# Graph network on one core: block offsets read eight at a time, node rows made in two wide products

**Profiler page.** One profiled execution on the slowest core, in us unless ns is written; L12 is line 12 of the kernel. 1 busy time (PEld: TensorE's weight loads), 2 busy tenths in 40 slices (PEclk: granted clock), 3 DMA queues, 4 the chain that ended last, 5 costly groups with the idle time before them and its releaser, 6 DMA issues. The chain is left out here.

```text
span 3132.5 us, 64320 instructions
## 1 busy us (share of the span) xinstructions
PE 2678.8 (86%) x11384; PEld 1581.5 (50%) x11384; DVE 2602.7 (83%) x6057; ACT 1717.4 (55%) x5224; POOL 1719.8 (55%) x1675
## 2 busy tenths in 40 slices
PE   3479899989998988897777876999999999999986
PEld 1235454445545444585566653444444444444446
DVE  6079999999999998626867745999999999999975
ACT  3433333333333333222333335888888888888854
POOL 0067777777777777201000005777777777777730
PEclk9999999999999999856999998999999999999995
DMA  9956666666666666402889994333333333333340
GB/s 243 316 99 100 99 101 96 99 97 97 99 99 97 99 99 94 36 1 62 224 216 222 225 225 113 88 88 88 87 88 88 87 88 88 87 88 88 87 39 26
DMA packets 628729, 349.82 MB, mean 112 GB/s; under 512 B 437796, under 2 KB 567491, under 8 KB 628282
## 3 DMA queue, kind: packets, MB, share of 16 engines
q0 software_dynamic: 85808, 191.51, 28.8%
q1 hardware_dynamic: 320800, 74.69, 14.8%
q10 hardware_dynamic: 222048, 82.76, 10.4%
HBM read 269.80 MB, written 138.18 MB: 130 GB/s over the span
## 5 line engine op out<-in xcount | busy, mean ns | idle before, releaser
L623 PE MATMUL pa<-msg,hot 128*125 128x449 f32 (+1 forms) x3328 | 1432.5, 574 | 159.3 <-DVE msg L1278 103.6
L575 POOL DMA_INDIRECT ring<-table,ring x832 | 849.4, 1021 | 385.4 <-issue 210.2
L623 PEld LDWEIGHTS pa<-msg,hot 128*125 128x125 f32 x3328 | 601.5, 191 | 809.5 <-issue 686.4
L912 ACT ACTIVATE gsh<-ring 128x160 f32<-128x160 f32 x832 | 287.9, 417 | 516.5 <-DMA ring<-table,ring 438.9
L1208 DVE TENSOR_TENSOR acc<-acc,pa 125x449 f32 (+1 forms) x832 | 525.0, 631 | 11.2 <-PE pa L623 10.9
L605 POOL DMA_INDIRECT ring<-rows,idx x416 | 427.1, 1027 | 188.2 <-issue 188.2
L605 POOL DMA_INDIRECT x_all<-rows,idx x416 | 428.1, 1029 | 126.7 <-issue 125.8
L623 PE MATMUL pw<-fc,hT 64*128 64x192 f32 (+1 forms) x3328 | 431.8, 358 | 0.0
L623 PE MATMUL pw<-x_all,hot 125*128 x1664 | 333.1, 331 | 89.9 <-issue 75.9
L922 ACT ACTIVATE gsh<-x_all 128x160 f32<-128x160 f32 x1248 | 408.4, 421 | 0.1
L922 ACT ACTIVATE gsh<-ring 128x160 f32<-128x160 f32 x1248 | 408.4, 420 | 0.0
(11 more groups left out here) (234 smaller groups left out, 3285.7 us busy)
## 6 DMA issues: line engine op xcount, KB each, us to landing
rows<-msg ACTq DMA_DIRECT2D x208, 320.0 KB, 5.4
keyb<-keyD SPq DMA_DIRECT2D x104, 256.0 KB, 4.7
ordE<-in_edge_attr POOLq DMA_DIRECT2D x1, 19880.0 KB, 120.4
rows<-ordE SPq DMA_DIRECT2D x208, 64.0 KB
rows<-ordE ACTq DMA_DIRECT2D x208, 64.0 KB
ring<-table,ring POOLq DMA_INDIRECT x832
ring<-ord SPq DMA_DIRECT2D x416, 16.0 KB
ring<-ordM SPq DMA_DIRECT2D x416, 10.0 KB
```

What stands on the lines that cost most here:

```text
L575: pool.indirect_dma_start(gath[:, u % SL, t * F:(t + 1) * F], None, table, bass.IndirectOffsetOnAxis(ap=src_t, axis=0)).then_inc(gathered[ ...
L623: return nc.tensor.matmul(o, l, r, start=start, stop=stop)
L912: last = nc.scalar.activation(x_sh0[:, b2, t, :], gath[:, u2 % SL, t * F:(t + 1) * F], ACT.Copy, scale=rowsM[:, u2, t * META:t * META + 1])
```

**Timings so far.**

| what | value |
|---|---|
| time, median of 3 runs | 3137.44 us (3129.27 to 3138.11) |
| profiled execution | 3134.2 us, span 3132.5 us |
| PE busy | 2678.8 us, 86% |
| PEld (weight loads) busy | 1581.5 us, 50% |
| DVE busy | 2602.7 us, 83% |
| ACT busy | 1717.4 us, 55% |
| POOL busy | 1719.8 us, 55% |

**Computes.**

```python
# layer 0: gathers by src, mean by dst
x = layernorm(x + L0(x, node_vec1, edge_attr_16, edge_attr_4, src, dst, ...))
# layer 1
s, v = x[:, :64], x[:, 64:].reshape(N, 32, 3)
skip_s = s @ W_skip0                                # 64 -> 96
skip_v = einsum('nmi,mk->nki', v, W_skip1)
s = s @ W_nl0                                       # 64 -> 64
v = einsum('nmi,mk->nki', v, W_nl1)
w = relu(edge_feature @ W_fc1) @ W_fc2
xs, xv = s[dst], v[dst]
tp = ...                                            # products of w, xs, xv and edge_attr
agg = segment_sum(tp, src, N) / 32
x = layernorm(x + gate(agg @ W_out + skip))
```

**Modification.** The weights of the scalar part are loaded with the skip columns first, so that the 64 input rows of the scalars make 96 skip columns and 64 node columns in one product, and the 96 input rows of the vectors make 96 node columns and 96 skip columns in a second one. The output lies in one row as skip, node, node, skip; the node columns 96 to 255 are copied as before, the skip columns as two pieces of 96 in one copy. In the pass the sequencer of TensorE loads eight block offsets every fourth step with one call, and uses them from registers.

```diff
-            sp.dma_start(node_s[1][:, 0:S], W_nl0).then_inc(s_w, 16)
-            sp.dma_start(node_s[1][:, S:S + 96], W_skip0).then_inc(s_w, 16)
+            sp.dma_start(node_s[1][:, 96:96 + S], W_nl0).then_inc(s_w, 16)
+            sp.dma_start(node_s[1][:, 0:96], W_skip0).then_inc(s_w, 16)
...
-        def node_columns(k):
-            w = node_s[k].shape[1]
-            return [(node_s[k][:, 0:S], 0, 0), (node_v[k][:, 0:96], 1, S),
-                    (node_s[k][:, S:w], 0, F), (node_v[k][:, 96:192], 1, F + w - S)]
...
-                    for n, (w, c, col) in enumerate(node_columns(k)):
-                        rws = S if c == 0 else 96
-                        last = mm(pa[0:BN, j % 2, col:col + w.shape[1]], xT[0:rws, j, c, :], w)
-                    last.then_inc(s_mm[k], 1)
+                    mm(pa[0:BN, j % 2, 0:F], xT[0:S, j, 0, :], node_s[1][:, :])
+                    mm(pa[0:BN, j % 2, F:F + 192], xT[0:96, j, 1, :], node_v[1][:, :]).then_inc(s_mm[k], 1)
...
+            offs = [pe.alloc_register(f"off{n}") for n in range(8)]
+
             def place(s):
...
+                if s % 4 == 0:
+                    pe.load(offs, xoff_i[0:1, 2 * s:2 * s + 8])
                 for t in range(T):
                     if t % 2 == 0:
-                        q = s * 2 + t // 2
-                        at_ = pe.value_load(xoff_i[0:1, q:q + 1], min_val=0, max_val=(NB - 1) * F)
+                        at_ = pe.snap(offs[s % 4 * 2 + t // 2], min_val=0, max_val=(NB - 1) * F)
                     last = mm(pw[:, b, t, 0:F], hot_all[0:BN, b, t * TILE:(t + 1) * TILE], x_sb[:, bass.ds(at_, F)])
                 last.then_inc(x_got, 1)
...
-                    s_out_ = side[:, bass.ds(b * SIDE, KEEP[k])]
-                    if k == 0:
-                        a = attr[:, bass.ds(b, 1)]
-                        nc.scalar.activation(t_out, pa[0:BN, j % 2, 0:F], ACT.Copy, scale=a).then_inc(s_ev[k], 1)
-                        nc.scalar.activation(s_out_, pa[0:BN, j % 2, F:F + KEEP[k]], ACT.Copy, scale=a).then_inc(s_ev[k], 1)
-                    else:
-                        nc.scalar.copy(t_out, pa[0:BN, j % 2, 0:F]).then_inc(s_ev[k], 1)
-                        nc.scalar.copy(s_out_, pa[0:BN, j % 2, F:F + KEEP[k]]).then_inc(s_ev[k], 1)
+                    skip = pa[0:BN, j % 2, :].rearrange("p (a c) -> p a c", c=256)[:, :, 0:96]
+                    nc.scalar.copy(t_out, pa[0:BN, j % 2, 96:96 + F]).then_inc(s_ev[k], 1)
+                    nc.scalar.copy(side[:, bass.ds(b * SIDE, SIDE)].rearrange("p (a c) -> p a c", c=96), skip).then_inc(s_ev[k], 1)
```

**Outcome.** The changed kernel takes 3092.51 us (median of 4 runs, 3088.95 to 3100.35), the kernel before in the same comparison 3135.4 us (3129.27 to 3138.11). The profiled execution of the changed kernel took 3100.35 us, span 3098.7 us.

What follows compares the result with a forecast made beforehand. The prediction took TensorE to bound the node stretch, and busy DMA engines and VectorE to leave little gain in the pass. Savings of 18 us and 10 us sum to 28 us, 3137 to 3109 us, range 3086 to 3125.

Steps and rivals of the forecast that it cites:

- both terms: Between the loops: 18 us from the node rows' wide products and 10 us from fewer register reads in the pass.
- The node rows: Node stretch, TensorE-bound at half clock: two wide products take 1.72 us a block, 0.87 us less than four products' 2.59 us.
- The 22 us for 25 blocks: Node stretch: total saving from 0.87 us a block, counted as 18 us for better-clocked first blocks and VectorE waits.
- The pass was sized at 10 us: Pass: perhaps 50 us of TensorE gaps go with the dropped reads, but only 10 us counted as time.
- The step that failed: Pass: little of TensorE's freed time counts, because DMA engines are already busy for 0.89 of the stretch.
- the second reason given: Pass: VectorE's mask and sort stages fill most of a step; its mask waited for TensorE only 70.9 us in 207 steps.
- the 75 us of unexplained gaps: Pass: gaps of about 0.4 us before products, 75.1 us over 1,648 product records, put down to register reads.
- The rival of 3202 us: Pass: wide read costs eight single ones, 52 reads add 83 us, about 3202 us; held unlikely, chance of slower 0.04.
- The argument that a read costs its trip and not its words: Pass: a single read's cost looks like the trip to memory and not the word, so the wide read stays cheap.

**Why the prediction was right in direction and range and wrong in its split.**

**The total and the direction held.** The forecast was 28 us off, to 3109 us, in a range of 3086 to 3125. Measured were 3092.5 us, 43 us off the 3135.4 us before: inside the range, but half as much again as was counted, because both terms were counted too low.

**The main cause of the gain.** TensorE's sequencer read a block offset from memory twice in every step of the pass, and these reads set TensorE's pace. With the reads changed alone, to one read of eight words every fourth step, the kernel took 3104.16 us against 3130.25 us: 26 us. With the two wide products alone it took 3110.33 us: 20 us. At the end of the pass a step took 1.94 us with two reads. In the changed kernel, with most of the sort keys no longer loaded, so that its copies waited only 5.1 us for stores, steps without a read took 1.09 to 1.27 us.

**The node rows came near the forecast, partly by luck, and were then cut too far.** The forecast was 1.72 us a block at half clock in place of 2.59 us; measured were 1.75 us. It started from 0.39 us for a product of 160 columns in the pass, a quarter of the 1.56 us that four products take there, and doubled that for half clock. But the 1.56 us hold a register read: in the kernel that reads ahead of all four products they take 1.35 us, or 0.34 us each. Doubled, and in proportion for 192 columns, this would have given 1.49 us a block. Measured at half clock were 0.82 us for 160 columns and 0.93 us for 192, so the read in the base stood in for something else that the doubling missed. What that is, no run here shows. The 22 us for 25 blocks were then lowered to 18 us for blocks at a better clock and for waits. The measured 20 us lie between: at 0.84 us a block, 25 blocks give 21 us, so nearly every block counted.

**The pass was sized at 10 us and gave 26 us.** The step that failed is that little of TensorE's freed time would count because the DMA engines were busy for 0.89 of the stretch. They were not the limit. With the loads of sort keys cut almost entirely in the kernel before, the DMA share fell to 0.53 and the time did not move clear of noise (3127.52 us against 3130.25 us, ratio 0.9995, interval 0.9982 to 1.0007). In the changed kernel the same share of 0.89 carried 234 GB/s in place of 222, and later in the pass 0.94 carried 246 where 0.93 had carried 226. The Trainium skill's page "Perfetto Trace Analysis", section "Identifying the Most-Contended Engine", says to judge DMA by HBM utilization, which the page takes from the DMA throughput, instead of occupancy, since 16 DMA engines make occupancy misleading. These traces agree: 0.89 of busy time left room for more traffic.

**VectorE was the second reason given, and it was weighed too heavily.** Its mask waited for TensorE only 70.9 us in 207 steps, and that was read as a sign that VectorE filled most steps outside the last ones, which have no sort stage; about half of the wait, 36.8 us, lies in the last 26 steps. But it was busy for only 67 of the 100 us from 1600 to 1700 us, and it did not hold back the gain: with the key loads cut in the changed kernel the pass went from 433.0 to 384.8 us with the same masks and sort stages, and VectorE was busy for 81 of those 100 us.

**The gaps were too small a measure of the reads.** The forecast took the 75 us of unexplained gaps between products as what the reads cost. A read also stretched the run of products: four products took 1.56 us with a second read in their middle, 1.35 us without one. At the end of the pass two reads cost 1.94 - 1.09 = 0.85 us a step. Over 208 steps that is an estimated 177 us of TensorE's time, against the gaps' 75 us.

**Why not more came of it.** Four steps of TensorE at their best fell from 7.8 to 5.9 us, which would be an estimated 99 us over 52 groups of four; 26 us came out. Most of the rest was held back by the DMA traffic. ScalarE's copies have to wait for stores to land before they can reuse a buffer, 133.7 us after the change and 80.2 us before. With the key loads cut in the changed kernel this wait fell to 5.1 us, the pass got another 48 us shorter and the kernel took 3045.0 us, 47 us less. The same cut took away the 80.2 us of the kernel before as well, and there it brought nothing that can be told from noise. So the change moved the limit of the pass from TensorE's reads towards the DMA traffic. The remaining 25 us or so of the estimate are not accounted for.

**The rival of 3202 us, a wide read as dear as eight single ones, did not come about.** With all eight words read in every step, 208 reads of eight, the kernel took 3095.16 us. At the end of the pass a step took 1.77 us, and 1.72 us with two words in every step. The argument that a read costs its trip and not its words held as far as these two runs tell.

**What to carry to other kernels.**

A high DMA busy share in a stretch does not make it DMA-bound, and a wait for a landing does not either: here a share of 0.89 and 80.2 us of waits for stores were both taken away without a gain that could be told from none. What tells is the time after some of the traffic is cut. Where a sequencer reads addresses from memory between short products, eight words in one read, ahead of the products, cost about as much as two; here one read a step already gave most of the gain. What the reads cost is read from the spacing of steps with and without them, not from the gaps alone.

**What was not expected of the hardware.**

A read that follows steps without one cost more than a read in every step. At the end of the pass, in the changed kernel with the key loads cut, the step with the read took 2.45 us against 1.09 us for its neighbour, 1.36 us more. With a read in every step, a step took 1.72 to 1.77 us, some 0.65 us more than 1.09 us. No run here tells why.

The node stretch depends on when TensorE's clock falls to its lower level. The clock in the 20 us around its start, first before the change and then after:

```profile
1290.00:1310.00 20.00, 14.73 (x98) 11.04 (x97) 11.04 (x22) 4.58 (x10) 0.82 (x1) 1.00 0.17 52
```
```profile
1290.00:1310.00 20.00, 15.01 (x57) 8.99 (x56) 12.47 (x25) 3.49 (x8) 0.82 (x1) 0.84 0.26 44
```

Before, the first blocks of the sums ran at 2.4 GHz until about 1310 us, 10 us into the stretch; after, at 1.2 GHz from about 1306 us, almost the start of the stretch. The register reads alone had an early fall too (granted clock 0.60 in these 20 us) and a stretch of 169.0 us; the wide products alone had a late one (1.00) and 143.2 us. The two kernels with the wide products and a read in every step also had the fall some 10 us into the stretch, and 143.1 us each. Compared like with like, 164.0 to 143.2 us and 169.0 to 148.6 us, the wide products are worth 20 to 21 us, and the 15 us between the two first traces understate them.
